# A decoder layer with routed experts: the fill of the record slots issued in the second attention

### What is the reference?

```python
# x, ctx: (128, 64, 128) f32, 16 heads of 8, 8 experts of 128 -> 256 -> 128
x = x + self_attention(layernorm(x))            # causal, with a decay by distance
x = x + cross_attention(ctx, layernorm(x))      # keys and values from ctx, bias by distance and parity
xt = layernorm(x).reshape(T, D)                 # T = 8192 tokens
probs = softmax(xt @ Wg); pT = probs.T
_, top_idx = top_k(pT, T // E)                  # each expert picks 1024 tokens
tok2exp = where(assigned, argmax(masked), argmax(pT))
for e in range(E):
    h = gelu(xt @ W1[e], approximate=False) @ W2[e]
    out = out + where(tok2exp == e, weights, 0)[:, None] * h
x = x + out
```

### What was edited?

The fill and its wait for the empty row move in the program of SyncE from behind the first loads to behind the fourth context and mask load. To place it there, the second round of the loop over the context loads is written out ahead of it.

```diff
@@ -347,10 +347,6 @@
             sp.dma_start(w_in[:, 1, :, :], a["w_cross"]).then_inc(s_w[1], 16)
             sp.dma_start(cst[:, C_SAME:C_COLS], a["cst"][:, C_SAME:C_COLS]).then_inc(s_cst2, 16)
 
-            sp.wait_ge(s_empty, 2)
-            sp.dma_start(a["slots"].rearrange("(n p) r -> p n r", p=P),
-                         empty[:, :].unsqueeze(1).to_broadcast([P, ROUTED, REC])).then_inc(s_slots, 16)
-
             sp.wait_ge(s_split, 5)
             for c in range(2):
                 for part in range(3):
@@ -365,7 +361,13 @@
 
             for c in range(2):
                 load(c, c)
-            with sp.Fori(1, BLOCKS // 2) as i:
+            for par in range(2):
+                load(2 + par, par)
+            sp.wait_ge(s_empty, 2)
+            sp.dma_start(a["slots"].rearrange("(n p) r -> p n r", p=P),
+                         empty[:, :].unsqueeze(1).to_broadcast([P, ROUTED, REC])).then_inc(s_slots, 16)
+
+            with sp.Fori(2, BLOCKS // 2) as i:
                 for par in range(2):
                     load(i * 2 + par, par)
```

### Where does the old version spend its time?

How to read it: one execution, slowest core, us unless ns; L and a number is a source line. 1 busy time by engine, 2 the same in 40 slices (tenths; PEclk the granted TensorE clock), 3 DMA queues, 4 the chain that set the end, 5 groups by cost and what they waited for, 6 DMA issues and landing times. The chain is left out here.

```text
span 826.9 us, 33966 instructions
## 1 busy us (share of the span) xinstructions
PE 703.6 (85%) x13597; PEld 522.2 (63%) x13597; DVE 649.9 (79%) x1688; ACT 529.0 (64%) x1064; POOL 537.7 (65%) x532
## 2 busy tenths in 40 slices
PE   7868999999998888899989998859677899969970
PEld 3656766766766666666766776644344576759970
DVE  6767889989988788889999998877699786346850
ACT  4656777777877677677877787636632376526740
POOL 5837888878888878788888887631000067706775
PEclk9889999999999999999999999988989999999995
DMA  8931000000000000010001030000000023329110
GB/s 228 326 108 26 2 0 0 0 0 0 0 0 18 18 17 18 17 27 17 14 14 27 16 96 20 4 2 1 0 0 1 1 100 120 117 73 346 54 45 24
DMA packets 46309, 39.17 MB, mean 47 GB/s; under 512 B 11834, under 2 KB 41988, under 8 KB 46236
## 3 DMA queue, kind: packets, MB, share of 16 engines
q1 hardware_dynamic: 42140, 28.69, 12.1%
q0 software_dynamic: 4096, 9.50, 3.4%
HBM read 20.22 MB, written 18.46 MB: 47 GB/s over the span
## 5 line engine op out<-in xcount | busy, mean ns | idle before, releaser
L901 POOL TENSOR_TENSOR logit<-logit,top 128x1024 f32<-128x1024 f32 x128 | 243.8, 1905 | 37.5 <-DVE top L745 37.3
L624 ACT ACTIVATE probT<-probT_ps 128x512 f32<-128x512 f32 x256 | 139.2, 595 | 90.1 <-PE probT_ps L466 89.3
L745 DVE TENSOR_REDUCE top<-logit 128x16 f32<-128x1024 f32 x128 | 156.0, 1218 | 3.3
L466 PE MATMUL probT_ps<-cst,logit 128*128 128x128 f32 x1024 | 140.4, 281 | 9.9 <-ACT logit L619 8.7
L466 PEld LDWEIGHTS probT_ps<-cst,logit 128*128 128x128 f32 x1024 | 111.8, 142 | 43.2 <-issue 35.4
L619 ACT ACTIVATE logit<-logit 128x1024 f32<-128x1024 f32 x128 | 135.9, 1061 | 1.2 <-POOL logit L901 1.2
L479 PEld LDWEIGHTS out_ps<-v_bd,probT 128*32 128x32 f32 x8192 | 83.5, 110 | 64.5 <-issue 47.3
L479 PE MATMUL out_ps<-v_bd,probT 128*32 128x18 f32 x8192 | 96.9, 187 | 21.6 <-issue 8.9
L1132 POOL DMA_INDIRECT slots<-record,place_i x48 | 46.6, 970 | 89.8 <-DVE record L1476 78.8
L871 POOL TENSOR_SCALAR k_bd<-k_sb,cst 128x512 f32<-128x512 f32 x128 | 86.9, 697 | 2.3 <-issue 0.9
L453 PE MATMUL score_ps<-k_bd,q_sb 32*64 32x256 f32 x2048 | 76.0, 390 | 12.4 <-issue 8.5
(11 more groups left out here) (212 smaller groups left out, 1202.3 us busy)
## 6 DMA issues: line engine op xcount, KB each, us to landing
slots<-empty SPq DMA_DIRECT2D x1, 7224.0 KB, 30.5
f_record<-slots SPq DMA_DIRECT2D x6, 1032.0 KB, 8.9
ctx_in<-in_ctx SPq DMA_DIRECT2D x16, 256.0 KB, 2.7
w<-in_L_ffn_W SPq DMA_DIRECT2D x16, 128.0 KB, 2.4
f_record<-slots SPq DMA_DIRECT2D x8, 129.0 KB, 2.3
out<-x_all SPq DMA_DIRECT2D x4, 256.0 KB, 2.3
out<-res,f_record POOLq DMA_INDIRECT x56
cst<-in_cst SPq DMA_DIRECT2D x1, 852.0 KB, 6.4
```

What stands on the lines that cost most here:

```text
L466: mm = pe.transpose(probT_ps[:, m, :], logit[2 * w + t][:, 2 * m:2 * m + 2, :], ident)
L624: act.activation(probT[t][:, 4 * half:4 * half + 4, :], probT_ps[:, 4 * half:4 * half + 4, :], ACT.Copy).then_inc(s_pTe, 1)
L745: dve.tensor_reduce(top[2 * w + t][:, :], logit[2 * w + t][:, :, :], AX.X, ALU.max).then_inc(s_top, 1)
L901: pool.tensor_tensor(logit[2 * w + t][:, :, :], logit[2 * w + t][:, :, :], top[2 * w + t][:, :].unsqueeze(2).to_broadcast([P, HEADS, SEQ]) ...
```

### How fast was the old version?

| | before |
|---|---|
| median of 3 runs, us | 829.32 (828.52 to 831.67) |
| the profiled execution, us | 828.7 |
| its span, us | 826.9 |
| mean granted clock of TensorE | 0.964 |
| PE busy, us (share of the span) | 703.6 (85%) |
| DVE busy | 649.9 (79%) |
| POOL busy | 537.7 (65%) |
| ACT busy | 529.0 (64%) |
| mean DMA traffic, GB/s | 47 |
| fill of the slots: KB, us from issue to landing | 7224.0, 30.5 |

### What did the forecast say?

The prediction took a tight four-engine pipeline headed by PE as the bound, with no wait for loads. Its terms, -1.7 us and +1.7 to 3.4 us, summed to 0 to +1.7 us; it forecast 829.6 us, range 826 to 833 us.

### Faster or slower?

New time over old: 1.0068, so slower.

The change makes the kernel slower: 834.75 us (832.19 to 836.12, 7 runs) against 829.19 us (826.79 to 831.67, 7 runs) before, a ratio of 1.0068 with a 95% interval of 1.0052 to 1.0084. That is 5.6 us or 0.7% more, outside the predicted range of 826 to 833 us around 829.6 us.

What follows compares the result with a forecast made beforehand.

Steps and rivals of the forecast that it cites:

- That nothing waits for the fill or its duration, so that only what it disturbs can count: Both places: no engine needs the fill until the records are scattered, so its 30.5 us are off the path.
- That it acts by instructions that reach TensorE late: Start of the kernel: PE's 3.15 us stop inside a matmul group was taken for instructions late behind the fill's packets.
- The gain in the first stage: Start of the kernel: removing the fill gives back 3.15 - 1.46 = 1.7 us, at most 3.2 us.
- the loss in the second attention: Near 280 us: one or two PE stops under the fill each grow from 1.46 to 3.15 us, losing 1.7 to 3.4 us.
- That nothing waits for the fifth context load, queued behind the fill: Second attention: this load lands by about 315 us, its transposes come near 331 us, so they do not wait.
- The way to a faster kernel: First stop pulled 4.7 us at ScalarE, later loop's instructions come early enough: about 825 us; chance 0.12 of over 0.5% faster.

### Why was the prediction wrong?

**The main cause.** The kernel became 5.6 us slower because the burst of the fill, some 29 us with all DMA engines busy, was moved from one stretch in which TensorE still gets its instructions by DMA to another such stretch, where it costs more. In the trace, 5.8 us were gained in the first stage and 13.4 us lost between the first and the fourth block of the cross attention: 7.6 us net between the two profiled executions, whose spans differ by 7.4 us (the medians by 5.6). With the same fill issued in the middle of a loop, where no instructions were transferred under it, the kernel took 822.4 us (self attention) and 821.4 us (cross attention) against 827.5 us of the kernel before on the same chip. That the fill moved out of the first loads is thus a gain of 5 to 6 us by itself; where it went to took it back twice over.

**That nothing waits for the fill or its duration, so that only what it disturbs can count: right.** The fill took 30.5 us before and 29.2 us after, and no engine waited for it. It was issued at 278.2 us, a little ahead of the 280 to 285 us that were forecast, as the gain of the first stage brought it forward.

**That it acts by instructions that reach TensorE late: right, as far as the runs show.** At one point of the program PE stopped 3.15 us with the fill running and 0.38 us without it; at another 1.49 us without and 5.20 us with it, and the packet of instructions stood 2 to 3 us ahead of the restart at each of the long ones (3.15, 3.66 and 5.20 us). The profile names neither the engine of a packet nor the packet that a stop waits for; both are read from these positions. Writing out the loop of loads alone changed nothing (827.49 against 827.51 us).

The Trainium skill, Runtime: NRT & Kernel Launch, section "Instruction fetch mechanics", calls the cost of crossing a 16 KiB block "one DMA tail-bump, mostly hidden". The trace agrees where the queues are quiet, with stops of up to 1.5 us, and does not under the fill, with 3.15, 3.66 and 5.20 us; there the measurement decides. The Trainium skill, DMA: Bandwidth & Descriptors, section "Queues, rings and completion order", says that each DMA engine takes its queues in turn, a whole packet at a time; no run here shows how many packets of the fill an instruction block waited behind.

**The gain in the first stage, put at 1.7 us, at most 3.2: it measured 5.8 us.** This term took the length of one stop less that of a quiet one. The stop fell to 0.38 us, another of 0.97 us at 36.69 us went as well, and what followed the stops went with them. In the timeline of PE before:

```profile
36.69 0.56 PE L479 MATMUL out_ps<-v_bd,probT 128*32 128x18 f32 x43 [0.97 <-issue]
```

Between the transposes of x that start at 28.50 and 49.53 us the old kernel needed 21.0 us, the changed one 16.1 us (28.28 to 44.36). The granted clock from 40 to 50 us was 0.83 before and 1.00 after.

**The step that failed: the loss in the second attention, put at 1.7 to 3.4 us, one or two stops that grow from 1.46 to 3.15 us. It measured 13.4 us.** This is the term that put the time outside the range. Three things were missed in it. First, it let each stop grow to 3.15 us at the most, as if the one stop seen under the fill were a bound; the two that count were 3.66 and 5.20 us. Second, it counted only stops that were visible before; the one of 3.66 us, ahead of the context transposes, had no idle time before, nor had a third of 1.14 us. The four stops from 280 to 308 us add up to 11.5 us, against 2.95 us for the two of before, so 8.5 of the 13.4 us are stops. Third, the rest, 4.9 us, came behind them: DVE had been idle for 6.06 us when it went on at 308.4 us and ACT for 7.40 us at 311.3 us, and TensorE then ran slower. The table by windows of the changed kernel (columns: length, busy time and count of PE, PEld, DVE, ACT, POOL, granted clock as a share of full speed, DMA share, GB/s):

```profile
290.00:295.00 5.00, 1.40 (x18) 1.07 (x10) 3.40 (x6) 1.36 (x3) 2.87 (x3) 1.00 1.09 317
295.00:300.00 5.00, 4.16 (x16) 2.92 (x17) 0.50 (x2) 2.40 (x5) 1.87 (x3) 0.66 1.10 287
300.00:305.00 5.00, 2.61 (x112) 1.55 (x111) 2.28 (x2) 2.87 (x5) 2.61 (x3) 1.00 1.09 250
305.00:310.00 5.00, 2.19 (x54) 1.27 (x53) 1.56 (x6) 0.00 (x0) 1.98 (x3) 0.64 0.32 74
310.00:315.00 5.00, 5.00 (x28) 4.04 (x21) 2.71 (x6) 2.41 (x4) 1.94 (x2) 0.50 0.00 0
315.00:320.00 5.00, 5.00 (x177) 4.37 (x176) 3.54 (x6) 4.17 (x8) 2.19 (x3) 0.84 0.01 3
```

After the stop of 3.66 us the granted clock is 0.66, and around and after that of 5.20 us 0.64 and then 0.50, from 310 to 315 us, where 0.50 is the lower of its two levels, 1.2 and 2.4 GHz. The kernel before had 1.00 in all of these windows, as in:

```profile
305.00:310.00 5.00, 5.00 (x111) 4.05 (x95) 4.79 (x13) 3.94 (x9) 3.00 (x4) 1.00 0.01 3
310.00:315.00 5.00, 4.28 (x128) 3.27 (x116) 4.60 (x13) 3.87 (x8) 3.97 (x4) 1.00 0.02 3
```

In the changed kernel PE is busy all of the ten microseconds from 310 to 320, and the DMA engines are already idle. How the 4.9 us divide between the slower clock and the refilling of the pipeline was not separated. Both terms of the prediction were too small, the gain by 4.1 us and the loss by 10.0 to 11.7 us. The two errors work against each other, so the time came nearer to the forecast than either term, which is luck.

**That nothing waits for the fifth context load, queued behind the fill: right.** It took 12.2 us to land, by 308 us, and its transposes came at 340.08 us, 18.5 us behind those of the block ahead of them (18.6 us before); in the kernel with the fill in the cross attention's loop even an issue of 10.10 us did no harm.

**The way to a faster kernel: half of it was there.** It named 825 us if the first stop pulled more than its own length behind it and the later instructions came early enough. The first half held, 5.8 us; the second failed at this place, and in the middle of the loops, where no instructions came under the fill, the kernel took 822.4 and 821.4 us.

**Why two sites that looked alike are not.** The prediction compared a start-up stretch with a stretch at 280 us and took both for a pipeline with a stop per block. The stop is a mark of code that is still being brought in: it comes 2 to 3 us behind a packet of instructions in both places. As the program is written, the pipeline's body covers two blocks: one body is written out at the start, a hardware loop repeats the next six, two more are written out around the change from self to cross attention, and a second loop follows. Each written-out body, and the first round of a loop, is code that has not run before. The DMA view of the kernel before has 4 packets of q8, the queue with the 16 KB packets of instructions, from 0 to 50 us, 7 from 50 to 100, none from 100 to 200, 8 from 250 to 300, 9 from 300 to 350, and none from 400 to 450. The 28 to 31 us of the fill hurt in the stretches with packets and did nothing in those without. The Trainium skill, Runtime: NRT & Kernel Launch, section "Instruction fetch mechanics", gives TensorE an instruction store of 2048 instructions. As an estimate from it, a loop body of two blocks, some 1,500 matmuls and weight loads (757 of each in 30 us), would fit; the absence of packets from 100 to 200 us agrees.

### What carries over to other kernels?

A large transfer that nothing waits for is not always free. In this kernel it belongs where the engines run from code that they already hold, in the middle of a hardware loop, and not at program start, behind a change of loop, or where bodies are written out. The DMA view tells such stretches apart by its rows of instruction packets, and the timeline of TensorE by idle times inside a group of identical matmuls with "issue" as their cause. Count the packets that a burst will cover, not only the stops that show before, and add what a stop of several microseconds takes with it in clock and refilling.

### What did the runs show that was not expected?

A burst of 7.4 MB in 27.9 us next to four busy engines cost them nothing measurable inside a loop: 756 matmuls in the 30 us around it, 757 in the 30 us ahead. And the position of a 29 us transfer that is never waited for moved the kernel over a range of almost 12 us: against the kernel before beside it, by 5.6 us up behind the fourth context load and by 6.1 us down behind the tenth.
